# Mixture-of-experts layer after a graph layer: the whole first-layer result kept in PSUM where VectorE makes its low half

## The edit

For the experts whose low half VectorE makes, ScalarE writes the whole value into the `z1` bank that it read it from, in place, and VectorE subtracts from the bank. TensorE waits, before it writes such a bank again, for VectorE's subtraction and no longer for ScalarE's `h1e`. The tile `h1e` in SBUF is left to the experts of GpSimd and shrinks from two buffers to one.

```diff
-        h1e = sb("h1e", [P, 2, TN])
+        h1e = sb("h1e", [P, TN])
...
             def h1_low(t, e):
                 if LOW_BY[e] == "pool":
                     pool.wait_ge(s_h1e, t * E + e + 1)
-                    nc.gpsimd.tensor_tensor(h1e_lo[:, e % 2, :], h1e[:, e % 2, :], h1e_hi[:, e % 2, :].bitcast(F32),
+                    nc.gpsimd.tensor_tensor(h1e_lo[:, e % 2, :], h1e[:, :], h1e_hi[:, e % 2, :].bitcast(F32),
                                             ALU.subtract).then_inc(s_h1lo["pool"], 1)
...
             def h1_low(t, e):
                 if LOW_BY[e] == "dve":
                     dve.wait_ge(s_h1e, t * E + e + 1)
-                    TT(h1e_lo[:, e % 2, :], h1e[:, e % 2, :], h1e_hi[:, e % 2, :].bitcast(F32),
+                    TT(h1e_lo[:, e % 2, :], z1[e % 2][:, :], h1e_hi[:, e % 2, :].bitcast(F32),
                        ALU.subtract).then_inc(s_h1lo["dve"], 1)
...
                 nc.scalar.activation(h1e_hi[:, e % 2, :], z1[e % 2][:, :], ACT.Relu, bias=eb1_col[:, e:e + 1])
-                nc.scalar.activation(h1e[:, e % 2, :], z1[e % 2][:, :], ACT.Relu, bias=eb1_col[:, e:e + 1]) \
-                    .then_inc(s_h1e, 1)
+
+                whole = z1[e % 2][:, :] if LOW_BY[e] == "dve" else h1e[:, :]
+                nc.scalar.activation(whole, z1[e % 2][:, :], ACT.Relu, bias=eb1_col[:, e:e + 1]).then_inc(s_h1e, 1)
...
                 if t * E + e >= 2:
-                    pe.wait_ge(s_h1e, t * E + e - 1)
+                    if LOW_BY[e] == "dve":
+                        semaphore, value = h1_low_done(*divmod(t * E + e - 2, E))
+                        pe.wait_ge(semaphore, value)
+                    else:
+                        pe.wait_ge(s_h1e, t * E + e - 1)
                 three_pass(z1[e % 2][:, :], e1_hi[:, e, :], e1_lo[:, e, :], xT_hi[:, t % 2, :], xT_lo[:, t % 2, :]) \
                     .then_inc(s_z1, 1)
```

## The program it belongs to

```python
x = x + gin(layernorm(x), adj)       # (adj @ x + (1+eps) x), then two dense layers, 256 hidden
f = layernorm(x)
gates = softmax(top_2(softmax(relu(f @ rw1 + rb1) @ rw2 + rb2)))
h1 = relu(einsum('bsd,edh->bseh', f, expert_w1) + expert_b1)    # every expert, 6 of 128 x 128
h2 = relu(einsum('bseh,ehf->bsef', h1, expert_w2) + expert_b2)
out = einsum('bsef,efo->bseo', h2, expert_w3) + expert_b3
x = x + sum over the two chosen experts of gate * out
```

## The kernel as it stood

| what | value |
|---|---|
| median of 3 runs | 466.91 us (465.47 to 467.14) |
| the profiled execution: its time / its span | 467.87 us / 466.0 us |
| granted TensorE clock, mean | 0.982 |
| PE busy | 430.5 us (92%) |
| VectorE (DVE) busy | 373.4 us (80%) |
| ScalarE (ACT) busy | 327.9 us (70%) |
| GpSimd (POOL) busy | 307.7 us (66%) |
| chain that ended last, shares | PE 54%, DVE 23%, DMA 9%, issue 6% |

### One profiled run, no edit

How to read it: one execution, slowest core, us unless ns; L and a number is a source line. 1 busy time by engine, 2 the same in 40 slices (tenths; PEclk the granted TensorE clock), 3 DMA queues, 4 the chain that set the end, 5 groups by cost and what they waited for, 6 DMA issues and landing times.

```text
span 466.0 us, 7902 instructions
## 1 busy us (share of the span) xinstructions
PE 430.5 (92%) x2414; PEld 356.9 (77%) x2414; DVE 373.4 (80%) x1049; ACT 327.9 (70%) x755; POOL 307.7 (66%) x267
## 2 busy tenths in 40 slices
PE   3388878899999999999999999999999999999996
PEld 3234657688888878888888788888887888888886
DVE  2357978798899898989799797979889797766753
ACT  1428967597777878698777868787777866666541
POOL 0427975988787886868777787878687875613221
PEclk9689989899999999999999999999999999999999
DMA  8999949958484857759584867869485305051351
GB/s 199 221 221 220 196 99 218 205 198 175 149 193 99 236 114 229 138 190 200 169 184 93 230 116 224 165 187 201 119 221 116 128 4 185 5 162 42 126 191 46
DMA packets 79637, 74.74 MB, mean 160 GB/s; under 512 B 10936, under 2 KB 73164, under 8 KB 79596
## 3 DMA queue, kind: packets, MB, share of 16 engines
q1 hardware_dynamic: 76866, 72.93, 64.7%
q10 hardware_dynamic: 2730, 1.32, 1.3%
HBM read 69.25 MB, written 4.98 MB: 159 GB/s over the span
## 4 chain that ended last, share of the span: by engine, by line
PE 54%; DVE 23%; DMA 9%; issue 6%; SPq 5%; ACT 1%; POOL 1%; ACTq 0%; POOLq 0%
PE bank L991 11%; PE bank L993 10%; PE bank L992 10%; PE bank L1092 10%; PE bank L1034 5%; DMA raw<-adj 5%; DVE h2e L616 4%; PE bank L1004 3%; DMA gate_all<-gate_rows 3%; DVE weight L663 3%; DVE gate_hi L669 3%; DVE adjT L552 2%; PE bank L1057 2%; DVE bn L594 2%; DVE x L587 2%
## 5 line engine op out<-in xcount | busy, mean ns | idle before, releaser
L440 POOL TENSOR_TENSOR adj_lo<-adjT,adj_hi 128x512 fp32r<-128x512 f32 x112 | 149.3, 1336 | 28.1 <-ACT adj_hi L786 28.0
L447 POOL TENSOR_TENSOR h1e_lo<-h1e,h1e_hi 128x512 fp32r<-128x512 f32 x48 | 62.3, 1298 | 67.5 <-ACT h1e L894 67.5
L1092 PE MATMUL bank<-e_sb,h2e 128*128 128x128 f32 x768 | 96.6, 276 | 4.4 <-DVE h2e L616 4.4
L1092 PEld LDWEIGHTS bank<-e_sb,h2e 128*128 128x128 f32 x768 | 93.0, 192 | 9.7 <-DVE h2e L616 6.5
L552 DVE STREAM_TRANSPOSE adjT<-raw 128x512 f32<-128x512 f32 x128 | 86.3, 689 | 13.6 <-POOL raw L416 8.7
L616 DVE SCALAR_TENSOR_TENSOR h2e<-bank,neg_eb,gate_all 128x512 f32<-128x512 f32 x96 | 69.3, 722 | 30.0 <-DMA gate_all<-gate_rows 22.2
L893 ACT ACTIVATE h1e_hi<-bank,bias_cols 128x512 fp32r<-128x512 f32 x96 | 65.5, 683 | 38.1 <-PE bank L993 37.9
L786 ACT ACTIVATE adj_hi<-adjT 128x512 fp32r<-128x512 f32 x112 | 68.2, 625 | 4.3 <-DVE adjT L552 4.3
L894 ACT ACTIVATE h1e<-bank,bias_cols 128x512 f32<-128x512 f32 x96 | 65.2, 679 | 0.0
L606 DVE TENSOR_TENSOR h1e_lo<-h1e,h1e_hi 128x512 fp32r<-128x512 f32 x48 | 44.8, 934 | 7.8 <-ACT h1e L894 7.3
L991 PE MATMUL bank<-adj_hi,xn_lo 128*128 128x512 f32 x112 | 46.9, 419 | 3.9 <-POOL adj_lo L440 3.9
(11 more groups left out here) (117 smaller groups left out, 812.5 us busy)
## 6 DMA issues: line engine op xcount, KB each, us to landing
raw<-adj SPq DMA_DIRECT2D x60, 512.0 KB, 9.6
gate_all<-gate_rows SPq DMA_DIRECT2D x48, 512.0 KB, 5.5
x<-x SPq DMA_DIRECT2D x16, 256.0 KB, 3.0
y_out<-y SPq DMA_DIRECT2D x16, 256.0 KB, 2.5
x_perm<-x SPq DMA_DIRECT2D x60, 64.0 KB, 2.1
raw<-adj ACTq DMA_DIRECT2D x4, 256.0 KB, 7.4
raw<-adj SPq DMA_DIRECT2D x4, 256.0 KB, 8.5
gate_rows<-gatesT SPq DMA_DIRECT2D x64, 12.0 KB
```

The costliest lines, as they stand in the source:

```text
L440: nc.gpsimd.tensor_tensor(adj_lo[:, n % SLOTS, :], adjT[:, n % RING, :], adj_hi[:, n % SLOTS, :].bitcast(F32), ALU.subtract).then_inc(s_ad ...
L447: nc.gpsimd.tensor_tensor(h1e_lo[:, e % 2, :], h1e[:, e % 2, :], h1e_hi[:, e % 2, :].bitcast(F32), ALU.subtract).then_inc(s_h1lo["pool"], 1)
L1092: last = mm(acc[:, n], h2e[:, e % 2, n], e3_sb[:, e, :], start=(e == 0 and k == 0), stop=False, skip_group_check=True)
```

## Measured

Change in run time: +7.2%.

The changed kernel takes 500.24 us (median of 4 runs, 499.56 to 502.75) against 467.02 us before: 1.0716 times as long, 95% interval 1.0656 to 1.0776. Its profiled execution took 499.95 us with a span of 498.1 us. TensorE is now busy 87% of the span in place of 92%.

What follows compares the result with a forecast made beforehand. TensorE, busy 92% of the span, was taken to bound the kernel. 2.3 us net in about 11 tiles gave 25 us, the tiles at either end some 3 us: 467 + 28 = 495 us, range 484 to 503.

Steps and rivals of the forecast that it cites:

- the wait: TensorE, expert 1 of a tile: stands 2.69 us until VectorE has subtracted expert 5 of the tile before; 2.3 us net.
- VectorE's way to the subtraction: VectorE, residual to expert 5's subtraction: 9.2 us of unbroken work, so the subtraction can't come earlier unless that work shrinks.
- a vanished wait before the matmuls on h2e: TensorE: the wait for h2e at 248.90 vanishes and gives back 0.40 us of the 2.69 us stall.
- 3 us at the ends: Tiles at either end, with less VectorE work: some 3 us more, an estimate, beside 25 us for about 11 tiles.
- The step that failed: TensorE: the change leaves it the same matmuls and moves one wait, 28 us in all; no clock loss was counted.
- The saving on VectorE: VectorE: 0.26 us saved on each of 48 subtractions lies off TensorE's path, except for the one counted.
- 671 forecast: VectorE: the subtraction gets shorter from the bank, 671 ns against 934 ns in the mean.
- The way to the other side: VectorE's gate operations: if a shifted phase freed them, some 2.4 us a tile and the stall would go: 465 us; no chance given.
- The reading that they wait for GpSimd: VectorE, ahead of the subtraction: three small gate operations a tile, at about 950 ns, wait for GpSimd's work.

## Afterwards

### Why the prediction was right, and the term that it lacked

The forecast was 495 us, 484 to 503, slower; measured were 500.24 us.

**The main cause is the wait, as forecast.** The change lets TensorE write a first-layer bank again only when VectorE has subtracted, and for expert 5 VectorE's fixed order comes to that 2.0 us after TensorE wants the bank for expert 1 of the next tile (in a middle tile of the kernel before, at 248.77 against 246.75). In the kernel after, TensorE stands 33.7 us in 16 waits for the subtraction. With the new wait alone, and the values in SBUF as before, the kernel took 514.99 us; with only expert 5's value put back to SBUF and its bank free after ScalarE, the changed kernel took 468.92 us, 1.0011 times the time before (0.9983 to 1.0040). So it is the release of one expert's bank, and neither ScalarE's write nor VectorE's read in the bank.

**VectorE's way to the subtraction stayed as long, as forecast.** The 9.2 us of unbroken work from the residual to the start of the subtraction are the same after the change. With the subtraction moved ahead of 1.45 us of other work on VectorE the stall fell from 2.58 to 1.14 us and the kernel to 475.69 us.

**The wait was priced a little too high.** Forecast were a stall of 2.69 us less 0.40 us for a vanished wait before the matmuls on h2e, in 11 tiles, and 3 us at the ends: 28 us. Measured were stalls of 2.58 us in 11 tiles, 2.08 us in one more and 3.05 us in the last three, and 4.4 us of waits for h2e less: 30.5 + 3.05 - 4.4 = 29.1 us of idle time. The tiles show less: from one expert 1 to the next, an undisturbed middle tile took 26.1 us before and 28.1 us after, where the clock stayed whole. That is 2.0 us net, not the 2.3 forecast, in part because the vanished wait gave back more than its 0.40 us: the 16 matmuls on h2e took 1.05 + 0.40 + 1.16 us in two pieces and 1.95 us in one. So the wait costs about 25 us, as the filling of the stalls below shows too.

**The step that failed: the stalls were priced as time in which TensorE stands, and the clock had no term.** The forecast read the matmuls around the stall as unchanged. After five of the twelve long stalls the granted clock fell to 0.50 (1.2 GHz), at a cost of 1.71 us of work each, 8.5 us together. With ten matmuls of no use put into each long stall, the falls behind them vanished and the kernel took 492.64 us in place of 500.24. So of the 33 us about 25 are the wait and about 8 the clock. That the total came within 5 us of the forecast is in part luck: the wait priced some 3 us too high stood against a clock priced at nothing. The Trainium skill, "TensorE: Matmul & The Clock Gate", section "HAM oscillation — how this bites in real kernels", describes a loop in which TensorE waits in every pass and starts the next pass at half clock; the trace agrees in part, since the clock fell to 0.50 in five of twelve passes, and about one microsecond after TensorE had resumed.

**The saving on VectorE lay off the path, as forecast.** The subtraction shrank from 934 to 685 ns in the mean (671 forecast), 11.9 us in sum. With the 32 subtractions of experts 1 and 3 left in the bank and expert 5 back in SBUF, 4.4 us of that saving remained (44.8 us of subtractions before, 40.4 in that run) and the time did not move. Most of the saving was expert 5's own, whose subtraction took 1.31 us in a middle tile before and 0.67 us after.

**The way to the other side did not come.** It would have needed the small gate operations on VectorE to become short; the three long ones took 2.90 us a tile in the mean after and 2.91 before. The reading that they wait for GpSimd is borne out: in the middle tiles of both kernels they take 1.16 to 1.24 us each, 3.6 of the 9.2 us together, and end 0.02 to 0.05 us after a GpSimd instruction, and in the last two tiles, where none ends with them, 0.16 to 0.19 us. No run shortened them, so that the stall would go with them is not shown.

### What to carry to other kernels

Where a value is kept in a bank of PSUM to make its reader faster, the bank's release moves from the writer to the reader: look up in the timeline at which place of its fixed order the reader's engine comes to it, and when TensorE wants that bank again. Read this for every user of the bank apart: here experts 1 and 3 were free and expert 5 alone cost the 33 us. And price a stall of TensorE twice, as time that it stands and as clock that it may lose behind it.

### What the runs showed of the hardware

- Of the eleven stalls of 2.58 us in the kernel after, five were followed by half clock, in every second tile from tile 2 to tile 10, and those of tile 12 and the odd tiles by none. Stalls of 1.14 us (the subtraction moved earlier) and of 0.26 us (the stalls filled with matmuls) were followed by none. The twelve stalls of 3.02 to 3.23 us in the kernel with the wait alone were followed by ten falls. Why one stall of 2.58 us is followed by a fall and the next isn't stays open.
- In the kernel before, all 48 subtractions on VectorE had both inputs in SBUF; 31 took 0.64 to 0.69 us and 17 took 1.31 to 1.65 us. Each of the 17 began while a GpSimd instruction was under way and ended 0.55 us after that instruction. Of the 31, thirty began with none under way, and one 0.08 us before a GpSimd instruction ended. So 934 ns is the mean of two kinds, and a bank isn't read faster than SBUF that GpSimd leaves alone: what the bank took away was the wait for GpSimd, as all 48 subtractions after the change took 0.65 to 0.69 us. A short subtraction on VectorE, beside GpSimd's instructions around it:

```profile
238.72 0.69 DVE L606 TENSOR_TENSOR h1e_lo<-h1e,h1e_hi 128x512 fp32r<-128x512 f32 x1
```

```profile
237.35 1.27 POOL L440 TENSOR_TENSOR adj_lo<-adjT,adj_hi 128x512 fp32r<-128x512 f32 x1
239.21 1.33 POOL L447 TENSOR_TENSOR h1e_lo<-h1e,h1e_hi 128x512 fp32r<-128x512 f32 x1 [0.59 <-ACT h1e L894]
```

And the GpSimd instruction under way when expert 5's subtraction began at 248.77, which took 1.32 us, to 250.09:

```profile
248.27 1.27 POOL L447 TENSOR_TENSOR h1e_lo<-h1e,h1e_hi 128x512 fp32r<-128x512 f32 x1 [1.01 <-ACT h1e L894]
```

The Trainium skill, "SBUF — State Buffer", section "SBUF: two separate sides", says that a VectorE operation with two inputs in SBUF and a GpSimd operation that reads SBUF lock each other out for the whole instruction; the 17 long subtractions agree with it, though no run here took GpSimd's work away.

- ScalarE wrote its result over its own input in the bank in 652 ns, and into SBUF in 676 ns.
